# Normalising, turning and gating each token as its attention returns

**Profiler page.** How to read it: one execution, slowest core, us unless ns; L and a number is a source line. 1 busy time by engine, 2 the same in 40 slices (tenths; PEclk the granted TensorE clock), 3 DMA queues, 4 the chain that set the end, 5 groups by cost and what they waited for, 6 DMA issues and landing times.

```text
span 633.6 us, 10105 instructions
## 1 busy us (share of the span) xinstructions
PE 496.7 (78%) x3486; PEld 335.1 (53%) x3486; DVE 308.4 (49%) x647; ACT 262.7 (41%) x804; POOL 82.1 (13%) x112
## 2 busy tenths in 40 slices
PE   2999999999996684950799999993791784499780
PEld 1874875866853442740476666672330764255450
DVE  0135765664757579972122222222699964022114
ACT  3347646656654320220444333441395022175530
POOL 2210300301200000006000000003340001200003
PEclk9999999999999898865799999997797795699986
DMA  8989000000200300006899999921697007389933
GB/s 282 361 329 340 2 2 0 0 0 1 67 2 0 134 0 0 1 1 215 286 377 379 374 381 335 328 72 50 208 369 269 0 20 254 112 315 374 366 124 91
DMA packets 66740, 108.00 MB, mean 170 GB/s; under 512 B 4096, under 2 KB 52888, under 8 KB 66704
## 3 DMA queue, kind: packets, MB, share of 16 engines
q1 hardware_dynamic: 64064, 100.32, 45.3%
q0 software_dynamic: 2640, 7.21, 3.4%
HBM read 97.69 MB, written 9.83 MB: 170 GB/s over the span
## 4 chain that ended last, share of the span: by engine, by line
PE 63%; DVE 21%; issue 5%; DMA 4%; ACT 3%; POOL 2%; SPq 0%; POOLq 0%; DVEq 0%; ACTq 0%
PE bank L884 15%; PE bank L666 13%; PE bank L906 9%; PE bank L778 5%; PE bank L684 5%; PE bank L920 5%; PE bank L657 3%; PE bank L792 3%; DVE arena L1278 2%; DVE arena L1662 2%; DVE arena L1334 2%; DVE S L1663 2%; DMA arena<-in_x_dram 2%; PE bank L864 2%; POOL xs L601 1%
## 5 line engine op out<-in xcount | busy, mean ns | idle before, releaser
L884 PE MATMUL bank<-arena 128*32 128x256 f32 x1600 | 96.6, 396 | 6.7 <-issue 3.8
L666 PE MATMUL bank<-arena 128*128 128x256 f32 (+1 forms) x360 | 85.7, 386 | 0.0
L1579 DVE STREAM_TRANSPOSE arena<-bank 128x512 f32<-128x512 f32 x50 | 35.6, 715 | 91.2 <-PE bank L884 83.4
L884 PEld LDWEIGHTS bank<-arena 128*32 128x32 f32 x1600 | 51.3, 114 | 48.6 <-issue 16.3
L778 PE MATMUL bank<-arena 128*128 128x256 f32 (+1 forms) x212 | 73.5, 495 | 3.0 <-ACT arena L1117 2.2
L666 PEld LDWEIGHTS bank<-arena 128*128 128x128 f32 (+1 forms) x360 | 67.1, 194 | 8.0
L684 PE MATMUL bank<-arena 128*128 128x512 f32 x144 | 67.6, 593 | 0.0
L906 PE MATMUL bank<-arena 128*128 128x256 f32 x272 | 61.7, 380 | 0.6 <-DVE arena L1588 0.6
L778 PEld LDWEIGHTS bank<-arena 128*128 128x128 f32 x212 | 40.2, 199 | 28.6 <-issue 20.7
L906 PEld LDWEIGHTS bank<-arena 128*128 128x128 f32 x272 | 50.3, 190 | 7.5 <-ACT arena L1186 1.0
L1173 ACT ACTIVATE arena<-bank,cur 128x128 f32<-128x128 f32 x34 | 13.7, 453 | 88.3 <-PE bank L864 88.3
(11 more groups left out here) (228 smaller groups left out, 670.1 us busy)
## 6 DMA issues: line engine op xcount, KB each, us to landing
arena<-in_L_ffn_W_dram SPq DMA_DIRECT2D x34, 1024.0 KB, 9.0
arena<-in_L_ffn_W_dram SPq DMA_DIRECT2D x16, 2048.0 KB, 12.8
arena<-in_x_dram SPq DMA_DIRECT2D x6, 2016.0 KB, 14.4
arena<-xs SPq DMA_DIRECT2D x25, 128.0 KB, 8.6
ys<-arena POOLq DMA_DIRECT2D x25, 128.0 KB, 5.4
xs<-zeros SPq DMA_DIRECT2D x1, 2176.0 KB, 18.7
arena<-in_L_ffn_b_dram SPq DMA_DIRECT2D x17, 128.0 KB, 10.1
xs<-zeros SPq DMA_DIRECT2D x1, 1664.0 KB, 20.1
```

The costliest lines, as they stand in the source:

```text
L666: ins = pe.matmul(b_conv[p % 2][:, 0:C], patchT[0:kn, p % 2, k, :], convT[0:kn, k, :], start=(k == 0), stop=(k == NCH - 1))
L884: ins = pe.matmul(dst[q * QD:(q + 1) * QD, g % 2 * 256:g % 2 * 256 + 256].rearrange("p (f n) -> p f n", n=QD), xTs[:, s, k, own], columns( ...
L1579: ins = dve.transpose(h_pre[:, :, :].rearrange("p f (a g n) -> p a g f n", a=2, g=2)[:, half], b_h[s % 2][half][:, :].rearrange("p (g f n) ...
```

**Starting point.**

| | before |
|---|---|
| median of 3 runs | 638.46 us (637.74 to 638.94) |
| the profiled execution, its time | 636.15 us |
| its span in the trace | 633.6 us |
| TensorE (PE) matmul busy | 496.7 us, 78% |
| VectorE (DVE) busy | 308.4 us, 49% |
| ScalarE (ACT) busy | 262.7 us, 41% |
| mean granted TensorE clock | 0.899 |

**Computes.**

```python
# second attention: 8 heads of 64, over the 5 tokens of an image (q, k, v from h)
q = _l2norm(q)
k = _l2norm(k)
logits = jnp.einsum('bhid,bhjd->bhij', q, k) * SCALE - SCALE
p = jnp.exp(logits)
row_sums = jnp.clip(p.sum(axis=-1, keepdims=True), EPS)
out = jnp.einsum('bhij,bhjd->bhid', p, v) / row_sums
out = out.transpose(0, 2, 1, 3).reshape(b, n, INNER) @ Wo
...
h = _layernorm(h + out, axis=-1)
# the last stage: one of 16 experts for each token
score = jax.nn.softmax(h.reshape(-1, 256) @ Wg + bg, axis=-1)
gate = jnp.max(score, axis=-1)
idx = jnp.argmax(score, axis=-1)
...
h = _layernorm(h + out_of_the_expert * gate, axis=-1)
```

**Modification.** VectorE forms mean and variance of each token right behind its statistics, and normalises token t three steps behind the weighing. ScalarE takes five roots instead of one, each between the copies of turned rows. TensorE turns the normalised token 0 ahead of the last token's sums, and the others between output and gate products. The turned normalised rows get memory of their own, `XT3`, at the end of an arena that is 1,280 columns longer.

```diff
--- before.py
+++ after.py
@@ -110,7 +110,7 @@
 
 
         IMG = CH * ROWS * IW
-        AR = 45400
+        AR = 46680
         arena = sb("arena", [P, AR])
 
         def at(off, size, pat=None, /, **kw):
@@ -215,8 +215,9 @@
         y_sb = at(o, SLOTS1 * C, "p (s c) -> p s c", s=SLOTS1); o += SLOTS1 * C
         b2_r = at(o, SLOTS1 * C, "p (s c) -> p s c", s=SLOTS1); o += SLOTS1 * C
         yg = at(o, 2 * T * C, "p (k t c) -> p k t c", k=2, t=T); o += 2 * T * C
-        assert o <= AR, o
-
+        assert o <= AR - KC * T * P, o
+
+        XT3 = at(AR - KC * T * P, KC * T * P, "p (k n) -> p k n", k=KC)
         rows_sb = sb("rows_sb", [P, 3 * C + 3 * C + 3 * C + C + E0 + E1])
         o = 0
 
@@ -972,19 +973,37 @@
             n += T
             assert n_turn[0] == TURNED_1
 
-            for t in range(T):
-                pe.wait_ge(rows_ready, R0 + 1 + 3 * T + t + 1)
+            weighed = R0 + 1 + 3 * T
+
+            def turn_normed1(t):
+                pe.wait_ge(rows_ready, weighed + T + (t + 1 if t else 0))
+                turn_rows(hB[:, t, :])
+
+            def attend(t):
+                if t == T - 1:
+                    turn_normed1(0)
+                pe.wait_ge(rows_ready, weighed + (t + 1 if t < T - 1 else T + 1))
                 sum_turned([weighted1[t % 3][:, i, :] for i in (0, 1, 4)], KI)
-                if t >= 1:
-                    project(OT, t - 1, a1wo_s, 0, C, n + t, KI)
-            project(OT, T - 1, a1wo_s, 0, C, n + T, KI)
-            n += T
-            for t in range(T):
-                pe.wait_ge(rows_ready, R0 + 1 + 4 * T + t + 1)
-                turn_rows(hB[:, t, :])
-            for t in range(T):
-                project(XT, t, wg_s, 0, E1, n + t + 1)
-            n += T
+
+            def out_project(t):
+                project(OT, t, a1wo_s, 0, C, n + t + (1 if t < T - 1 else 2), KI)
+
+            def gate_project(t):
+                project(XT3, t, wg_s, 0, E1, n + t + T + (1 if t else 0))
+            attend(0)
+            for t in range(1, T):
+                attend(t)
+                out_project(t - 1)
+            turn_normed1(1)
+            out_project(T - 1)
+            turn_normed1(2)
+            gate_project(0)
+            gate_project(1)
+            for t in range(3, T):
+                turn_normed1(t)
+                gate_project(t - 1)
+            gate_project(T - 1)
+            n += 2 * T
             pe.wait_ge(rows_ready, R0 + 1 + 5 * T + 1)
             rank(msum[:, 0, :], None, E1)
             pe.wait_ge(product_read, n_mm[0])
@@ -1252,18 +1271,25 @@
             act.wait_ge(logits_shifted, 3)
             act.activation(S1[:, :, :, :], S1[:, :, :, :], ACT.Exp, scale=16.0, bias=neg16[:, 0:1]).then_inc(attn_exps, 1)
 
-            for t in range(T):
+
+            def std1(t):
+                std(t, t + 1, n_std + T + t)
+            for t in range(T - 2):
                 rows_turned(OT, t, chunks=KI)
-            std(0, T, n_std + T)
-
-            act.wait_ge(product_ready, n_mm[0] + T)
-            for t in range(T):
-                rows_turned(XT, t)
+            std1(0)
+            rows_turned(OT, T - 2, chunks=KI)
+            std1(1)
+            rows_turned(XT3, 0)
+            rows_turned(OT, T - 1, chunks=KI)
+            for t in range(2, T):
+                std1(t)
+                rows_turned(XT3, t - 1)
+            rows_turned(XT3, T - 1)
             act.wait_ge(logits_shifted, 4)
             act.activation(lg2[:, :, :], lg[:, :, :], ACT.Exp).then_inc(attn_exps, 1)
             expert_tiles(ff1, NPAIR, False, ACT.Relu)
             for t in range(T):
-                std(t, t + 1, n_std + T + 1 + t)
+                std(t, t + 1, n_std + 2 * T + t)
 
         @block.vector
         def _(dve):
@@ -1698,7 +1724,13 @@
                 b = product()
                 dve.tensor_tensor(hX[:, t, :], b[:, 0:C], hA[:, t, :], ALU.add).then_inc(product_read, 1)
                 dve.wait_ge(product_read, n_mm[0])
-                return dve.bn_stats(stats[:, t, :], hX[:, t, :])
+                step(dve.bn_stats(stats[:, t, :], hX[:, t, :]))
+                dve.bn_aggr(mv[:, t, :], stats[:, t, :]).then_inc(var_ready, 1)
+
+            def attended_normed(t):
+                n_std[0] += 1
+                rstd(t, t + 1, n_std[0])
+                normed(hB[:, t, :], hX[:, t, :], t).then_inc(rows_ready, 1)
             for t in range(T):
                 pr = weighted1[t % 3]
                 if t >= 3:
@@ -1711,15 +1743,12 @@
                 dve.tensor_tensor(pr[:, 0:2, :], pr[:, 0:2, :], pr[:, 2:4, :], ALU.add).then_inc(rows_ready, 1)
                 if t >= 2:
                     attended(t - 2)
-            attended(T - 2)
-            step(attended(T - 1))
-            for t in range(T):
-                ins = dve.bn_aggr(mv[:, t, :], stats[:, t, :])
-            ins.then_inc(var_ready, 1)
-            n_std[0] += 1
-            rstd(0, T, n_std[0])
-            for t in range(T):
-                normed(hB[:, t, :], hX[:, t, :], t).then_inc(rows_ready, 1)
+                if t >= 3:
+                    attended_normed(t - 3)
+            for t in (T - 2, T - 1):
+                attended(t)
+                attended_normed(t - 1)
+            attended_normed(T - 1)
 
 
             for t in range(T):
```

**Predicted.** TensorE was to bind behind the last output product (521.8): 5.3 us of turns and gate products back to back end at 527.1 against 529.94, 2.8 us less, giving 635.7 us, range 634.2 to 638.1.

**Effect.** The changed kernel takes 633.39 us (median of 20 runs, 630.57 to 637.42) against 638.05 us before (20 runs).

A forecast was written before the change was run, and what follows sets the result against it.

The forecast's parts named there:

- the serial tail: Behind the last output product, from means to gate products ending at 529.94: most of it moves under the earlier tokens.
- the engine that was to bind at the end: Behind the last output product, TensorE was to bind, with 5.3 us back to back, ending at 527.1.
- VectorE's added work: Before the last token is weighed: two aggregations, one reciprocal and one normalisation, each with its wait, cost some 1.1 us.
- The last output product: On TensorE, after VectorE's delay and a turn of 0.4 to 0.5 us: ends near 521.8 instead of 520.2.
- VectorE's tail: Behind the last output product, VectorE adds, takes statistics and normalises tokens 3 and 4 until about 524.3.
- TensorE's tail: Behind the last output product: three turns of about 0.4 and five gate products of 0.82, 5.3 us, ending at 527.1.
- The table load of ScalarE: The 1.28 us load moves to about 507.4, ends before VectorE asks for the first root, and should cost nothing.
- Routing, scatter and experts: Behind the gate products: they start from the earlier end and should shift whole.
- The rival: VectorE waits for ScalarE's roots in the loop: 3.9 us lost against 2.8 won, 639.6 us; slower by over 0.2%: 0.08.

The follow-up runs named there:

- the first try: Kernel before plus nine products of constants in TensorE's idle gap behind the last output product, nothing moved: stretch 37.71 us, ratio to before 0.9946 (0.9924 to 0.9968).

**Why the prediction was wrong.**

The direction was right, and so was the idea that the serial tail goes under the earlier tokens. The size was not, and neither was the engine that was to bind at the end: 2.8 us were predicted, and 4.54 were found in the stretch from the first weighing to the last read of the gate's logits, 4.66 in the medians. (Of the 2.3 us between the predicted 635.7 and the measured 633.39, 0.4 is the starting point: 638.46 was the median of three executions, 638.05 that of twenty.)

- **VectorE's added work.** The prediction held that two aggregations, a reciprocal and a normalisation delay the last weighing by 1.1 us. It was handed over 1.15 us later, but 0.23 of that was there before any of this work, as TensorE's first sums ran slower in the profiled execution; the added work cost 0.9 us. The agreement with 1.1 is in part luck.
- **The last output product.** It was forecast 1.6 us later, through that delay and a turn in front of it. It ended 1.37 us later (30.77 against 29.40 us after the first weighing), 1.14 without the slower start; the turn in front of it cost 0.2 us and not the 0.4 to 0.5 of the forecast.
- **VectorE's tail.** The last token was to be normalised 2.5 us behind the last output product. It was 2.1 (525.78 against 523.64).
- **TensorE's tail, the step that failed.** The prediction took five gate products of 0.82 us and three turns of 0.4 us, 5.3 us back to back, and let TensorE bind. The 0.82 had been read where TensorE's granted clock was 0.50. In the changed kernel the clock stayed at 1.00, a gate product took 0.48 us and a turn 0.2 to 0.4, and TensorE was busy for 3.2 us of 3.9. It stood idle for 0.7 us until VectorE had normalised token 3 (525.27), turned token 4 as soon as that was normalised too (525.78), and the last gate product ended 3.8 us behind the last output product. So VectorE bound, and not TensorE: 5.3 against 3.8 is 1.5 of the 1.7 us by which the gain was forecast too small, and the last output product, which came 1.37 instead of 1.6 us later, is the other 0.2.
- **The rest.** The table load of ScalarE cost nothing: it ended at 510.95, and VectorE took the first root's reciprocal at 512.38 without idling. Routing, scatter and experts moved whole (16.3 and 16.4 us to the experts' first turn). The rival, VectorE losing a table load for each of three tokens, did not come about.

**The main cause of the outcome.** Before, TensorE was idle for 2.4 us behind the last output product and then did all turns and gate products at half the clock, one stage after the other. The change takes away both, and the two parts were measured apart, each in one profile. With the kernel before left as it is, and TensorE kept busy with products of constants in that gap and between the turns, the clock stayed at 1.00, 20 gate instructions took 2.30 instead of 4.29 us, and the stretch fell from 39.34 to 36.88 us: 2.46 of the 4.54 us are the clock (some 0.3 more if the time that the added products take is counted). The other 2.08 us (36.88 to 34.80) are the earlier work. VectorE's spreading pays only where TensorE starts early on what it yields: with VectorE's work spread as in the change but TensorE waiting for all five tokens, its wait filled and its clock at 1.00, the stretch was 37.48 us, 0.6 more than the old order at full clock (0.4 with the difference in the start taken off); unfilled it was 38.86 us, and the kernel's time was that of before (ratio 0.9985, 0.9962 to 1.0009). With the wait for all tokens taken away and each gate product behind the next token's turn, all of them behind the last output product, it was 34.51 us. So the turns ahead of the last output product are not needed; without them TensorE and ScalarE's copies bind in place of VectorE.

The prediction could have had most of this from the profile of before. It summed instructions of 128x16 at 0.21 us each without a look at the clock in that stretch, which stood at 0.50 from 522.6 on, while the output products of just before ran at 1.00. Had it asked what the change does to the 2.4 us gap, it would have seen that the gap closes. At the higher level a gate product takes half of 0.86 us by an estimate from the two levels, 0.43, and 0.48 as measured; with 0.48, three turns of 0.4 and five gate products are 3.6 us, not 5.3. VectorE's chain (2.5 us, then a turn of 0.44, a copy of 0.38 and a gate product of 0.48) is then the longer one with 3.8 us, and the forecast gain is 4.3 us.

What stays open: each kernel has one profile, and the clock didn't fall at the same place in all of them, so 2.46 us is the clock's cost in the one profiled execution of before. The times put more on the clock than the stretches do. With only the gap filled, the stretch fell by 1.6 us and the time by 3.4 (2.0 to 4.9); with the pauses between the turns filled too, by 2.5 and 3.3 (2.0 to 4.5). What the difference is, no run shows. That the clock is not all of the gain holds in the times as well: executed beside each other, the changed kernel without the turns ahead of the last output product had a median of 632.90 us, the kernel before with its gap filled 635.45, and the one in which TensorE waits for all tokens, with its wait filled, 636.12. What VectorE's spreading is worth alone, with TensorE turning each token when it is ready and all else as before, was not measured.

**What to carry to other kernels.**

- Read the granted clock of the stretch beside each duration of a TensorE row that goes into a sum. If the change opens or closes an idle gap of TensorE just before, price the rows at the other level: here the same gate product took 0.86 us at 0.50 and 0.46 to 0.48 at 1.00.
- Where work between two TensorE bursts is spread over earlier tokens, the gain comes when TensorE starts on each token as it is ready. Spreading VectorE's share while TensorE waits for the last token (38.86 against 39.34 us) was worth nearly nothing.
- To tell overlap from clock, fill the gap with products that nobody reads: it moves no work, and the remaining difference is the overlap. Look in the profile of the filled kernel whether the clock did stay up, and what the filling itself costs; the first try here met only a part of the low clock.

**What the runs showed of the hardware.**

- The clock fell in different places after like gaps. In the kernel before it was 0.50 as soon as TensorE began again after 2.4 us of idleness; it had been at 1.00 almost to the end of the gap (0.99 on the average of the gap). In the kernel that waits for all tokens it was still 1.00 for 2.2 us after an idle time of 2.2 us, and fell only behind the turns. In the kernel with only the gap filled it fell in the middle of the gate products, after pauses of 0.46, 0.30 and 0.29 us ahead of and between the turns. With one small product behind each turn it stayed at 1.00 to the end. But it also did so in the kernel that waits for all tokens with the wait filled, after pauses of 0.21, 0.35 and 0.28 us at the same places and with no product in them; so these runs don't show that the pauses decide it.
- Five turns of 128x256 through two banks took 2.4 us at the full clock (526.03 to 528.4 in the kernel that waits for all tokens with the wait filled), with TensorE busy for 1.8 us of them. Between the pairs it waits for ScalarE's copies, of 0.33 us each when two follow one another.
